# Mixture-of-experts kernel: other order of work in the first expert of a loop, and a smaller body for the spilled tile

### What does this kernel compute?

```python
zn = rmsnorm(z, norm_w)
combine = combine_weights(zn)      # [T, 8]: two groups of four are picked, one expert of two in each
h = silu(einsum('td,efd->tef', zn, w1))      # F = 1024
y = einsum('tef,edf->ted', h, w2)            # D = 512
z = z + einsum('ted,te->td', y, combine)
```

### Which lines change?

In the first expert of a loop DVE makes the combine weights (`combine`) ahead of the first hidden block rather than after block 5, does the three searches for the next expert after blocks 1 to 3 rather than ahead of blocks 4 to 6, does the search of the fourth tile after block 4, and (in the first loop) the low parts of W2 after blocks 4 to 6 rather than ahead of blocks 1 to 3. POOL issues the gathers of the second expert's rows ahead of the first expert's combine weights and fourth tile. In the later experts DVE loads the loop's end into a register ahead of the blocks, and scales the fourth tile's rows in a branch of its own at block 4. On PE and ACT the branch of the fourth tile holds one body in a loop in place of a first body and a loop with a second.

```diff
--- before.py
+++ after.py
@@ -285,18 +285,26 @@
         def rows_of(i):
             return last_rows if i == n_tiles - 1 else P
 
-        def overflow(eng, L, e, start, tile, more=None):
-
+        def last_tile(eng, L, e):
             if e == 0:
                 eng.wait_ge(s_table, L + 1)
-            end = eng.value_load(table[L][0:1, e + 1:e + 2], min_val=1, max_val=1 + LOOPS * E * OVER)
+            return eng.value_load(table[L][0:1, e + 1:e + 2], min_val=1, max_val=1 + LOOPS * E * OVER)
+
+        def overflow(eng, L, e, start, tile, more=None, end=None):
+
+            if end is None:
+                end = last_tile(eng, L, e)
             with eng.If(end > start):
-                tile(start)
-                with eng.If(end > start + 1):
-                    with eng.Fori(start + 1, end) as g:
-                        (more or tile)(g)
-                with eng.Else():
-                    pass
+                if more is None:
+                    with eng.Fori(start, end) as g:
+                        tile(g)
+                else:
+                    tile(start)
+                    with eng.If(end > start + 1):
+                        with eng.Fori(start + 1, end) as g:
+                            more(g)
+                    with eng.Else():
+                        pass
             with eng.Else():
                 pass
             return end
@@ -472,24 +480,26 @@
                 for t in range(M):
                     pool.wait_ge(s_idx0, M * L + t + 1)
                     gather(xin[:, t, :], zg[L], token(first, t), s_xin[t])
-                pool.wait_ge(s_wst, 16 * (L + 1))
-                for t in range(M):
-                    gather(wsel[:, first % 2, t, :], wt[L], token(first, t), s_wsel[t])
-                if L == 0:
-                    for b in range(2):
-                        pool.wait_ge(s_sumst[b], 16 * ((n_tiles + 1 - b) // 2))
                 for e in range(E):
                     k = first + e
-                    if e == 0:
-                        gather_over(L, k, start)
                     if e + 1 < E:
                         pool.wait_ge(s_idx, k + 2)
                         for t in range(M):
                             pool.wait_ge(s_xt, M * k + t + 1)
                             gather(xin[:, t, :], zg[L], token(k + 1, t), s_xin[t])
+                        if e == 0:
+                            pool.wait_ge(s_wst, 16 * (L + 1))
+                            for t in range(M):
+                                gather(wsel[:, k % 2, t, :], wt[L], token(k, t), s_wsel[t])
+                            if L == 0:
+                                for b in range(2):
+                                    pool.wait_ge(s_sumst[b], 16 * ((n_tiles + 1 - b) // 2))
+                            gather_over(L, k, start)
                         if k >= 1:
                             pool.wait_ge(s_yt, M * k)
                         for t in range(M):
+                            if e == 0:
+                                pool.wait_ge(s_wsel[t], 16 * (k + 1))
                             gather(wsel[:, (k + 1) % 2, t, :], wt[L], token(k + 1, t), s_wsel[t])
                     if k >= 1:
                         pool.wait_ge(s_add, 16 * M * k)
@@ -1241,19 +1251,33 @@
                     k = first + e
                     if e > 0:
                         take_y(k - 1, M - 1)
-                    for fb in range(KF):
-                        if fb < CH and (e > 0 or L == 0 and fb > 0):
-                            w2_lo(k, fb)
-                        if 1 <= fb - CH + 1 <= M and e + 1 < E:
-                            find(k + 1, fb - CH)
-                        h_lo(k, fb)
-                        if e == 0 and fb == 0:
-                            tables(L)
-                        if e == 0 and fb == 3:
-                            wait_counts(k)
-                            find_over(k, start)
-                        if e == 0 and fb == 5:
-                            combine(L)
+                    if e == 0:
+                        combine(L)
+                        for fb in range(KF):
+                            h_lo(k, fb)
+                            if fb == 0:
+                                tables(L)
+                            if 1 <= fb <= M:
+                                find(k + 1, fb - 1)
+                            if L == 0 and M < fb < M + CH:
+                                w2_lo(k, fb - M)
+                            if fb == M + 1:
+                                wait_counts(k)
+                                find_over(k, start)
+                        end = last_tile(dve, L, e)
+                    else:
+                        end = last_tile(dve, L, e)
+                        for fb in range(KF):
+                            if fb < CH:
+                                w2_lo(k, fb)
+                            if fb == CH:
+                                with dve.If(end > start):
+                                    scale_over(k, start)
+                                with dve.Else():
+                                    pass
+                            if 1 <= fb - CH + 1 <= M and e + 1 < E:
+                                find(k + 1, fb - CH)
+                            h_lo(k, fb)
 
                     def over(g):
                         dve.wait_ge(s_oxh, g)
@@ -1267,7 +1291,8 @@
                                           ).then_inc(s_oyt, 1)
 
                     def first_over(g):
-                        scale_over(k, g)
+                        if e == 0:
+                            scale_over(k, g)
                         over(g)
                         dve.nop().then_inc(s_ostep, 3)
                         dve.nop().then_inc(s_oi, 1)
@@ -1287,7 +1312,7 @@
                         scale_over(k + 1, g)
                         over(g)
 
-                    start = overflow(dve, L, e, start, first_over, more_over)
+                    start = overflow(dve, L, e, start, first_over, more_over, end)
                     more = e + 1 < E
                     for c in range(CH):
                         if k + 1 < E * LOOPS:
```

### Where does the old version spend its time?

How to read it: one execution, slowest core, us unless ns; L and a number is a source line. 1 busy time by engine, 2 the same in 40 slices (tenths; PEclk the granted TensorE clock), 3 DMA queues, 4 the chain that set the end, 5 groups by cost and what they waited for, 6 DMA issues and landing times.

```text
span 829.7 us, 11050 instructions
## 1 busy us (share of the span) xinstructions
PE 768.2 (93%) x3941; PEld 673.5 (81%) x3941; DVE 541.7 (65%) x1032; ACT 340.1 (41%) x590; POOL 254.8 (31%) x196
## 2 busy tenths in 40 slices
PE   5999999985999999999999998699999899999994
PEld 3778788674899898998989787578989788989883
DVE  6836765665687787877864265668686268686730
ACT  3424433343344363443634353325444325445430
POOL 0000000104442624426340451353353234352602
PEclk9999999998999999999999999889999999999998
DMA  6664554736667668676675693556766167765413
GB/s 236 150 213 172 171 209 145 277 100 200 144 217 180 169 172 203 219 172 170 159 187 176 164 155 92 172 132 217 175 197 159 39 178 214 181 191 141 78 15 38
DMA packets 56593, 136.44 MB, mean 164 GB/s; under 512 B 14448, under 2 KB 14448, under 8 KB 56512
## 3 DMA queue, kind: packets, MB, share of 16 engines
q1 hardware_dynamic: 40592, 102.27, 36.9%
q0 software_dynamic: 15920, 33.09, 22.1%
HBM read 108.40 MB, written 26.94 MB: 163 GB/s over the span
## 4 chain that ended last, share of the span: by engine, by line
PE 77%; issue 9%; DVE 5%; DMA 4%; POOL 2%; ACT 1%; POOLq 0%; SPq 0%; DVEq 0%; ACTq 0%
PE y_ps L906 9%; PE h_ps L867 9%; PE h_ps L869 9%; PE h_ps L868 9%; PE y_ps L907 9%; PE y_ps L908 9%; PE y_ps L705 4%; PE y_ps L707 4%; PE y_ps L706 4%; PE xt_ps L700 3%; PE y_ps L718 2%; PE h_ps L737 2%; DMA out<-y_ov,idx_out_ov 1%; DMA xin<-z_rows,idx 1%; DVE W L928 1%
## 5 line engine op out<-in xcount | busy, mean ns | idle before, releaser
L867 PE MATMUL h_ps<-area,W 128*128 128x384 f32 x512 | 171.4, 335 | 1.1 <-DVE area L928 0.6
L869 PE MATMUL h_ps<-area,W 128*128 128x384 f32 x512 | 171.2, 334 | 0.0
L868 PE MATMUL h_ps<-area,W 128*128 128x384 f32 x512 | 171.1, 334 | 0.0
L928 DVE TENSOR_TENSOR W<-raw,W 128x1024 fp32r<-128x1024 f32 (+1 forms) x132 | 156.8, 1203 | 13.1 <-ACT W L536 13.1
L536 ACT CAST W<-raw 128x1024 fp32r<-128x1024 f32 (+1 forms) x132 | 130.1, 1035 | 79.6 <-PE y_ps L908 79.1
L438 POOL DMA_INDIRECT xin<-z_rows,idx x48 | 60.5, 1260 | 320.2 <-DMA z_rows<-zbuf 162.1
L906 PE MATMUL y_ps<-W,hT 128*128 128x512 f32 x384 | 153.8, 401 | 3.9 <-issue 3.9
L907 PE MATMUL y_ps<-W,hT 128*128 128x512 f32 x384 | 151.2, 394 | 0.0
L908 PE MATMUL y_ps<-W,hT 128*128 128x512 f32 x384 | 151.2, 394 | 0.0
L928 DVE TENSOR_TENSOR hT<-tmp,hT 128x384 fp32r<-128x384 f32 x128 | 71.8, 562 | 62.0 <-ACT hT L601 61.4
L600 ACT ACTIVATE tmp<-h_ps 128x384 f32<-128x384 f32 x128 | 63.0, 492 | 116.6 <-PE h_ps L869 115.9
(11 more groups left out here) (173 smaller groups left out, 1025.4 us busy)
## 6 DMA issues: line engine op xcount, KB each, us to landing
raw<-w SPq DMA_DIRECT2D x128, 512.0 KB, 4.9
raw<-adj_t SPq DMA_DIRECT2D x11, 704.0 KB, 4.8
z_rows<-zbuf SPq DMA_DIRECT2D x22, 256.5 KB, 3.5
cb<-counts SPq DMA_DIRECT2D x16, 352.0 KB, 5.1
raw<-x SPq DMA_DIRECT2D x11, 256.0 KB, 3.6
half<-x SPq DMA_DIRECT2D x11, 256.0 KB, 2.7
out<-half SPq DMA_DIRECT2D x11, 256.0 KB, 3.7
hT<-z_rows SPq DMA_DIRECT2D x11, 256.0 KB, 5.3
```

Of the source, the lines that this page charges most:

```text
L867: pe.matmul(dst, w1_part(0, kd, fb), xT[0][:, kd, :], start=(kd == 0), stop=False)
L868: pe.matmul(dst, w1_part(0, kd, fb), xT[1][:, kd, :], start=False, stop=False)
L869: mm = pe.matmul(dst, w1_part(1, kd, fb), xT[0][:, kd, :], start=False, stop=(kd == KD - 1))
L928: dve.tensor_tensor(dst, src, hi.bitcast(F32), ALU.subtract).then_inc(ready, 1)
```

### How long did it take before?

| what | value |
|---|---|
| time, median of 3 runs | 832.26 us (832.03 to 833.47) |
| the profiled execution | 831.57 us, span 829.7 us |
| busy share PE / PEld / DVE / ACT / POOL | 93% / 81% / 65% / 41% / 31% |
| granted TensorE clock, mean of the span | 0.981 |
| L908, a matmul into y_ps, mean | 394 ns |
| L1177, one search (`find`), mean | 1539 ns |
| L928, low part of a weight chunk, mean | 1203 ns |
| L928, low part of a hidden block (`hT`), mean | 562 ns |
| gather of xin, issue to landing | 3.4 us |

### What did the forecast say?

PE was taken to bound the kernel, busy for 93% of the span. Stalls, slow clock and fourth tile summed to 832.3 - 19.6 - 3.8 - 1.7 = 807.2 us; 807.5 us was expected, range 803 to 814.

### Faster or slower?

The edit saved 3.9% of the run time.

The changed kernel takes 800.16 us (median of 4 runs, 799.14 to 800.44), against 832.14 us (4 runs) for the kernel before: a ratio of 0.9614, interval 0.9599 to 0.9629, or 32.0 us less. The profiled execution took 800.44 us with a span of 798.6 us, so between the two profiles there are 31.1 us to account for.

What follows compares the result with a forecast made beforehand.

Steps and rivals of the forecast that it cites:

- both stalls go: PE's waits of 10.0 and 10.3 us for the second expert's scaled rows, once per loop, go: 19.6 us back.
- the slow clock after them: PE's slow matmul and transposes after each stall return to speed: about 1.9 us twice, 3.8 us more.
- The 0.7 us of wait: PE's wait for scaled rows still left in the first loop, from DVE's two weight chunks and one scale; none in the second.
- rows come late because POOL issues in order: POOL waits 27 us for combine weights, starting the row gathers at 202.24 though their tokens were known at about 193.7.
- The 3.4 us from issue to landing: Second expert's row gathers, issued once tokens are known near 186, land 3.4 us after issue, at 189 to 192.
- the fourth tile's scale: PE's 2.6 us wait for it occurs once; made at block 4, it returns about 1.7 us.
- one body in place of two is nothing: The fourth tile's branch with one body in place of two was taken as nothing in the sum.
- The way to slower: Another DVE branch in 14 later experts, at 1.8 us of PE each, costs 25 us: 832.5 us or more; slower 0.03.

### Why was the prediction right about the stalls and too small in its sum?

The main cause: in the kernel before, the combine weights of a loop were made after the sixth hidden block of the first expert, at 191.7 us and 16 us later than they could be, and everything that queued up behind them made the second expert's rows late; PE stood still for 10.3 and 10.0 us and ran slow afterwards. Making the weights first, with nothing else changed, took 832.16 us down to 810.98, that is 21.2 of the 32.0 us.

**Forecast: both stalls go, 19.6 us, and the slow clock after them, 3.8 us.** Right, and a little small. The first experts of the two loops became 12.6 and 12.1 us shorter, 24.6 in all against 23.4: 20.3 us of waits, and 4.3 for the rest, which was put at 3.8. The 0.7 us of wait that the forecast left over for the first loop did not come: PE's transposes follow at once.

**Forecast: rows come late because POOL issues in order.** Right, but it is half of the story. POOL's new order alone gave only 8.4 us (823.78 us), since the sync queue too had waited for the combine weights and let four weight loads go just ahead of the gather of rows, which then took 7.05 us from issue to scale. With those loads issued earlier as well, it took 3.7 us, and the kernel 818.55 us against 833.05. The 3.4 us from issue to landing, which the forecast took for the gathers, is the shortest of the 48 in the kernel before, whose median is 3.9; in the first loop of the changed kernel the three gathers took 3.7 to 4.5 us. They were that quick beside loads that the sync queue had been issuing from 175.9 us on, right after the early store of the combine weights.

The Trainium skill, "DMA: Bandwidth & Descriptors", section "Issuing engines are not separate DMA queues", says that transfers started by the scalar, sync or gpsimd engine run on the same 16 DMA engines and interleave. The traces agree: with POOL's new order alone the busy share of the DMA engines was 1.03, at 417 GB/s, while the gather from POOL was under way beside the sync queue's loads.

**Forecast: the fourth tile's scale, 1.7 us.** Right: the wait of 2.6 us is gone and that expert is 1.66 us shorter; most of the rest went into the next wait (1.4 us ahead of the next expert's first block, in place of 0.6). This part was read from the two traces and not run by itself.

**Forecast: one body in place of two is nothing.** This is the step that failed. On PE the branch of the fourth tile held two copies of its body, and 15 of the 16 experts jump over both. Four of these jumps took 3.3 to 3.6 us; PE's queued work hid about 2.4 us of each, and 0.9 to 1.2 us of each showed as a gap ahead of `y_ps`. The row for it, 3.9 us of "issue" in 4 waits, was read, and used only as a bound for what an added branch might cost, not as a term of the sum. With one body in PE's branch and nothing else changed, the kernel took 827.82 us, 4.3 us less; in the changed kernel the four experts with these gaps are together 4.9 us shorter. With 24.6, 1.7 and 4.9 us in place of 23.4, 1.7 and 0, the sum of the gains is 31.2 us, and the two profiles are 31.1 us apart.

That the distance makes jumps long is shown: a third body that no expert enters cost 13.5 us (845.65 us) and made 14 of 15 jumps long. The fetched code went from 41 to 50 to 60 transfers of 16 KB with one, two and three bodies, so a body is about 9 to 10 KB, an estimate ((50 - 41) * 16 / 16 experts for the second). In the trace of the kernel before, a fetch of 0.9 to 1.3 us starts 1.0 us after each of the four long jumps began (jump at 407.2, fetch at 408.2), and each jump ends 1.3 to 1.4 us after its fetch has landed. One more jump, at 303.9, took 1.7 us: its fetch had begun 0.85 us ahead of it, and it too ended 1.4 us after the landing. With three bodies all 14 long jumps ended 1.3 to 1.5 us after a fetch had landed. So a long jump waits for its fetch. In the kernel after, fetches also start a microsecond after jumps (429.0 and 430.1) that took 0.3 us: those had ended before the fetch began.

The Trainium skill, "Runtime: NRT & Kernel Launch", section "Instruction fetch mechanics", says that code is fetched ahead in sequence in blocks of 16 KiB, and that a taken branch whose target is not among the blocks at hand has to wait for a fetch. The traces agree: a jump over one body took 0.2 to 0.33 us, and the long ones over two or three bodies ended 1.3 to 1.5 us after a fetch had landed.

**The way to slower: another branch on DVE in each of the 14 later experts.** It did not come. A typical expert takes 34.43 us before and after, and the new branches took 50 to 69 ns on DVE.

What stays open: how much ScalarE's smaller body brought, and how much the earlier searches. Neither was run by itself; ScalarE's jumps took 40 to 53 ns before and after, and the sum leaves little for it. Why just these four jumps over two bodies were long was not worked out either.

### What carries over to other kernels?

When a small result is late, list every queue that stands behind it in program order, not only the one whose wait the profile names: here a step of 2 us held up the gathers on one queue and the weight loads on another; reordering the first queue alone gave 8.4 us, and making the weights early, which freed both, 21.2 us. Put what is needed first ahead of what is merely ready later, and check whether bulk loads are released just ahead of a short transfer. And count a branch that is rarely entered by the code that it steps over: a row of "issue" waits at a jump is a term of the sum (here 3.9 us in the row, 4.9 us in the experts).

### What did the runs show of the hardware that was not expected?

A jump on PE's sequencer over two copies of a body of about 9 KB took 3.3 to 3.6 us in 4 of 15 cases, over three copies 2.5 us or more in 14 of 15, and over one copy never more than 0.33 us; on ScalarE, VectorE and GpSimd the jump over the fourth tile took 40 to 72 ns. Each long jump on PE ended 1.3 to 1.5 us after a fetch of 16 KB of code had landed. Code that is never run thus cost 13.5 us. And a stall of PE of only 2.34 us, with POOL's new order and the earlier loads, was followed by a granted clock of 0.57 over the next 4 us. This does not happen each time: after PE's wait of 2.58 us for the fourth tile's scale the granted clock was 1.00 over the next 4 us in the kernel before, and 0.62 after the same wait in the kernel with early combine weights.
